# Step-size weights on ACT's queue, and some forty units moved in the engines' orders, in a four-stage transformer kernel on 8 cores

**Profiler page.** One profiled execution on the slowest core, in us unless ns is written; L12 is line 12 of the kernel. 1 busy time (PEld: TensorE's weight loads), 2 busy tenths in 40 slices (PEclk: granted clock), 3 DMA queues, 4 the chain that ended last, 5 costly groups with the idle time before them and its releaser, 6 DMA issues.

```text
span 247.3 us, 4876 instructions; the slowest of 8 cores (245.3 to 247.3 us)
## 1 busy us (share of the span) xinstructions
PE 215.4 (87%) x1832; PEld 152.6 (62%) x1832; DVE 168.5 (68%) x374; ACT 181.2 (73%) x448; POOL 82.2 (33%) x107
## 2 busy tenths in 40 slices
...
GB/s 120 221 364 334 226 3 16 113 95 3 0 32 1 0 4 0 3 93 0 3 8 3 0 3 0 19 8 67 65 3 0 3 51 16 0 86 7 0 1 42
DMA packets 4715, 12.43 MB, mean 50 GB/s; under 512 B 643, under 2 KB 2644, under 8 KB 4436
## 3 DMA queue, kind: packets, MB, share of 16 engines
...
## 4 chain that ended last, share of the span: by engine, by line
PE 57%; DVE 21%; ACT 15%; issue 3%; DMA 1%; POOL 1%; SPq 0%; DVEq 0%; ACTq 0%
PE psum L578 9%; DVE neg_max L1284 9%; PE psum L913 6%; PE psum L1003 4%; PE psum L983 3%; PE psum L970 3%; PE psum L879 3%; PE psum L917 3%; DVE area L1189 3%; PE psum L760 2%; PE psum L680 2%; PE psum L949 2%; ACT area L1632 2%; PE psum L864 2%; PE psum L774 2%
## 5 line engine op out<-in xcount | busy, mean ns | idle before, releaser
L578 PE MATMUL psum<-early,area 128*128 128x128 f32 x198 | 30.1, 284 | 1.4 <-DVE area L1306 1.0
L1873 POOL TENSOR_TENSOR area<-area 128x512 f32<-128x512 f32 x8 | 10.2, 1275 | 60.3 <-DVE area L1336 60.3
L1632 ACT ACTIVATE area<-psum 128x1024 f32<-128x1024 f32 (+1 forms) x24 | 20.7, 879 | 12.5 <-PE psum L864 9.5
L578 PEld LDWEIGHTS psum<-early,area 128*128 128x128 f32 x198 | 23.0, 145 | 9.9 <-issue 4.2
L1867 POOL TENSOR_TENSOR area<-area 128x512 f32<-128x512 f32 x16 | 20.1, 1267 | 10.7 <-DVE area L1189 5.0
L1284 DVE TENSOR_REDUCE neg_max<-psum 128x2 f32<-128x768 f32 (+3 forms) x22 | 23.1, 1119 | 0.2 <-PE psum L839 0.2
L657 PE MATMUL psum<-bc_parts,bcst 96*128 96x256 bf16 x64 | 13.9, 334 | 7.3 <-ACT area L1541 4.7
L1416 ACT ACT_TABLE_LOAD x15 | 19.2, 1283 | 1.0 <-PEq L2072 0.7
L1852 POOL TENSOR_SCALAR staged_scales<-staged_scales 128x128 f32<-128x128 f32 x1 | 0.5, 527 | 56.3 <-DMA staged_tab<-in_tab_window 56.3
L1686 ACT ACTIVATE area<-psum,lmax 128x128 f32<-128x128 f32 x64 | 18.0, 387 | 0.1
L680 PE MATMUL psum<-area,early 128*128 128x256 f32 x64 | 17.4, 400 | 0.0
(11 more groups left out here) (270 smaller groups left out, 588.2 us busy)
## 6 DMA issues: line engine op xcount, KB each, us to landing
...
```

Source lines behind the costliest of these rows:

```text
L578: ins = nc.tensor.transpose(ps[:, j * 128:(j + 1) * 128], src[:, j * 128:(j + 1) * 128], ident)
L1632: fn(head_probs(g, jk).rearrange("p i e n -> p e i n"), ps, ACT.Exp).then_inc(sem("exps"), 1)
```

**Timings so far.**

| what | value |
| --- | --- |
| median time of 3 runs | 249.88 us (249.81 to 249.99) |
| time of the profiled execution | 249.11 us |
| span of its slowest core (core 5) | 247.3 us |
| spans of the 8 cores | 245.3 to 247.3 us |
| mean granted TensorE clock of the cores | 0.953 to 0.998 |
| PE busy | 215.4 us (87%) |
| ACT busy | 181.2 us (73%) |
| DVE busy | 168.5 us (68%) |
| POOL busy | 82.2 us (33%) |
| chain that ended last | PE 57%, DVE 21%, ACT 15%, issue 3%, DMA 1% |

**Computes.**

```python
x = L0_attn_x                                            # (8, 512, 128)
x = x + _layernorm(_L0_attn_ref(_layernorm(x), ...))     # selective scan (s6), gated attention
x = x + _layernorm(_L0_ffn_ref(_layernorm(x), ...))      # silu(x @ wg.T) * (x @ wu.T) @ wd.T, hidden 384
x = x + _layernorm(_L1_attn_ref(_layernorm(x), ...))     # causal attention, 16 heads of 8
x = x + _layernorm(_L1_ffn_ref(_layernorm(x), ...))      # 2 layers: window attention, 8 heads of 64, and gelu feed-forward
...
# the part that the moved weights feed
x_dbl = u @ xproj_w.T
dt, Bm, Cm = jnp.split(x_dbl, [DT_RANK, DT_RANK + DSTATE], axis=-1)
dt = jax.nn.softplus(dt @ dt_w.T + dt_b)
A = -jnp.exp(A_log)
def step(h, inp):
    dt_t, B_t, C_t, u_t = inp
    dA = jnp.exp(dt_t[..., None] * A)
    h = dA * h + (dt_t * u_t)[..., None] * B_t[:, None, :]
    return (h, jnp.einsum('bdn,bn->bd', h, C_t))
```

**Modification.** The transfer of the step-size weights (8 rows of `wts`, 8 KB) is issued by ACT, as its first unit, instead of by SP behind two other transfers. In the orders some forty of 909 units stand a few places earlier or later. Where PE's order changed, the PSUM banks were assigned anew, so nearly all numbers behind @ differ. Among the moves: `1.xrT` and `0.bc_mid` ahead of `0.sp_inv` on ACT, `2.skip` ahead of `1.dtu` and `1.sp_sum` ahead of `1.bc_rest` on DVE, `1.centre` ahead of `1.dbu.1` on POOL, `0.probs_turn` behind `1.r_in` and `2.centre_products` ahead of `1.h_out` on PE. The arithmetic is the same.

```diff
 def preparation():
 
-    return [("DVE", "offsets"), ("POOL", "zeros")] + [("SP", "fetch", i) for i in range(len(FETCHES))] + [
+    return [("DVE", "offsets"), ("POOL", "zeros")] + [("ACT", "fetch_dt")] + [("SP", "fetch", i) for i in range(len(FETCHES)) if FETCHES[i] != "wts_dt"] + [
...
 ORDER = {
     "PE": """
-        2.dt_fold@1 0.xr_turn@0 0.dt@7 0.bc@0 1.xr_turn@2 0.da_room@5 1.dt@4 1.bc@3 0.b_spread.1@7 0.c_spread.1@2 1.da_room@0 0.b_spread.0@4
...
-        1.b_spread.6@5 1.c_spread.2@6 1.c_spread.5@2 0.y_sum.7 1.y_sum.1 1.c_spread.3@6 1.y_sum.2 1.c_spread.4@7 1.b_spread.7@6 0.z_in@5 1.y_sum.3
-        1.c_spread.7@7 0.score_base@5 1.c_spread.6@6 1.y_sum.4 0.scores 0.r_in@2 1.y_sum.5 0.u_in@6 1.y_sum.6 1.y_sum.7 1.v@5 0.probs_turn@7 1.z_in@0
-        1.r_in@1 1.score_base@3 1.scores 0.av@4 0.h_out@0 2.mix_products@2 1.u_in@7 1.probs_turn@1 1.av@3 2.shift_products@4 1.h_out@5
-        2.centre_products@6 0.fx_turn@7 0.f_gate.0@0 0.f_gate.2@7 0.f_gate.1@1 0.f_up.1@3 0.f_up.0@2 0.f_up.2@5 0.f_down@7 1.fx_turn@0 1.f_gate.1@1
...
+        2.dt_fold@0 0.xr_turn@1 0.dt@0 0.bc@1 1.xr_turn@2 0.da_room@3 1.dt@2 1.bc@0 0.b_spread.1@1 0.c_spread.1@5 1.da_room@6 0.b_spread.0@2
...
+        1.b_spread.6@3 1.c_spread.2@2 1.c_spread.5@4 0.y_sum.7 1.y_sum.1 1.c_spread.3@2 1.y_sum.2 1.c_spread.4@0 1.b_spread.7@2 0.z_in@3 1.y_sum.3
+        1.c_spread.7@0 0.score_base@3 1.c_spread.6@2 1.y_sum.4 0.scores 0.r_in@4 1.y_sum.5 0.u_in@2 1.y_sum.6 1.y_sum.7 1.v@0 1.z_in@1 1.r_in@3
+        0.probs_turn@5 1.score_base@6 1.scores 0.av@7 0.h_out@7 2.mix_products@0 1.u_in@6 1.probs_turn@5 1.av@6 2.centre_products@7
+        2.shift_products@5 1.h_out@6 0.fx_turn@0 0.f_gate.0@0 0.f_gate.2@4 0.f_gate.1@3 0.f_up.2@2 0.f_up.1@6 0.f_up.0@4 0.f_down@7 1.fx_turn@6
...
     "DVE": """
-        2.offsets 0.ln_stats.0 0.xr 2.dt_folded 1.ln_stats.0 1.xr 0.normed.0 0.sp_relu 0.bc_rest 0.sp_1pe 0.sp_sum 0.sp_rest 0.bc_low 0.dt_sum 0.dtu
-        1.sp_relu 1.bc_rest 1.sp_1pe 1.sp_sum 1.bc_low 1.sp_rest 1.dt_sum 1.dtu 0.scan.2 0.scan.3 2.skip 1.normed.0 0.scan.0 0.scan.1 0.hc.1 0.hc.0
+        2.offsets 0.ln_stats.0 0.xr 2.dt_folded 1.ln_stats.0 1.xr 0.bc_rest 0.normed.0 0.sp_relu 0.sp_1pe 0.sp_sum 0.sp_rest 0.dt_sum 0.bc_low 0.dtu
+        1.sp_1pe 1.sp_relu 1.sp_sum 1.bc_rest 1.bc_low 1.sp_rest 1.dt_sum 2.skip 1.dtu 0.scan.2 0.scan.3 1.normed.0 0.scan.0 0.scan.1 0.hc.1 0.hc.0
...
     "ACT": """
-        0.rms 0.xrT 1.rms 0.ln_rstd.0 0.sp_abs 0.sp_exp 0.bc_high 0.sp_ln 0.sp_inv 1.xrT 0.bc_mid 2.decay 1.ln_rstd.0 1.sp_abs 1.sp_exp 1.bc_high
...
+        2.fetch_dt 0.rms 0.xrT 1.rms 0.ln_rstd.0 0.sp_abs 0.sp_exp 0.bc_high 0.sp_ln 1.xrT 0.bc_mid 0.sp_inv 2.decay 1.ln_rstd.0 1.sp_abs 1.sp_exp
...
     "POOL": """
-        2.zeros 2.bias_split 0.dbu.1 0.dbu.0 1.dbu.1 0.dbu.2 1.centre 0.dbu.3 1.dbu.0 0.dbu.4 0.dbu.5 1.dbu.2 2.halved 1.dbu.3 0.dbu.6 0.dbu.7 1.dbu.4
...
+        2.zeros 2.bias_split 0.dbu.1 0.dbu.0 1.centre 1.dbu.1 0.dbu.2 1.dbu.0 0.dbu.3 0.dbu.4 0.dbu.5 1.dbu.2 2.halved 1.dbu.3 0.dbu.6 0.dbu.7
...
     "SP": """
-        0.load 2.fetch.2 2.fetch.1 1.load 2.fetch.3 2.fetch.4 2.fetch.8 2.fetch.5 2.fetch.0 2.fetch.6 2.fetch.7 2.fetch.10 2.fetch.9 2.fetch.11 2.fetch.12
...
+        0.load 2.fetch.2 1.load 2.fetch.3 2.fetch.4 2.fetch.8 2.fetch.5 2.fetch.0 2.fetch.6 2.fetch.7 2.fetch.10 2.fetch.9 2.fetch.11 2.fetch.12
...
+                def fetch_dt():
+                    a, b = WTS_PARTS["wts_dt"]
+                    eng.dma_start(wts[0:RANK, a:b], wts_d[0:RANK, a:b]).then_inc(sem("fetched_wts_dt"), 16)
```

More of the change, by code:

```diff
@@ L187 @@
[L187 to L214, removed]
@@ L215 @@
-        0.g_in.1.0@2 0.g_in.1.2@1 1.l_out.1.1@0 0.a_in.1.1@1 0.a_in.1.2@7 1.f_centre.1@0 0.a_in.1.0@6 1.f_var.1@7 0.f_out.1@1 1.g_in.1.2@0
-        1.g_in.1.1@2 1.g_in.1.0@3 1.a_in.1.2@0 1.a_in.1.1@2 1.a_in.1.0@7 1.f_out.1@0
+        2.dt_fold@0 0.xr_turn@1 0.dt@0 0.bc@1 1.xr_turn@2 0.da_room@3 1.dt@2 1.bc@0 0.b_spread.1@1 0.c_spread.1@5 1.da_room@6 0.b_spread.0@2
+        0.b_spread.4@1 0.b_spread.2@0 1.b_spread.1@2 1.b_spread.0@2 0.c_spread.0@0 0.b_spread.3@2 1.c_spread.1@5 0.y_sum.0@0 0.b_spread.5@5
@@ new lines @@
+        1.b_spread.2@1 1.b_spread.3@2 0.c_spread.2@5 0.y_sum.1 1.b_spread.4@5 0.c_spread.3@2 0.y_sum.2 1.c_spread.0@1 0.c_spread.4@2 0.y_sum.3
+        0.b_spread.7@5 0.b_spread.6@2 1.b_spread.5@5 0.c_spread.5@1 0.y_sum.4 0.c_spread.6@2 0.v@5 0.y_sum.5 1.y_sum.0@1 0.c_spread.7@2 0.y_sum.6
+        1.b_spread.6@3 1.c_spread.2@2 1.c_spread.5@4 0.y_sum.7 1.y_sum.1 1.c_spread.3@2 1.y_sum.2 1.c_spread.4@0 1.b_spread.7@2 0.z_in@3 1.y_sum.3
+        1.c_spread.7@0 0.score_base@3 1.c_spread.6@2 1.y_sum.4 0.scores 0.r_in@4 1.y_sum.5 0.u_in@2 1.y_sum.6 1.y_sum.7 1.v@0 1.z_in@1 1.r_in@3
@@ new lines @@
+        0.probs_turn@5 1.score_base@6 1.scores 0.av@7 0.h_out@7 2.mix_products@0 1.u_in@6 1.probs_turn@5 1.av@6 2.centre_products@7
+        2.shift_products@5 1.h_out@6 0.fx_turn@0 0.f_gate.0@0 0.f_gate.2@4 0.f_gate.1@3 0.f_up.2@2 0.f_up.1@6 0.f_up.0@4 0.f_down@7 1.fx_turn@6
+        1.f_gate.1@6 1.f_gate.0@7 1.f_gate.2@4 1.f_up.0@3 0.ax_turn@2 1.f_up.2@0 1.f_up.1@1 0.k_in@2 0.q_in@4 1.f_down@3 0.select_queries.2@4
+        0.v_in@1 0.select_keys.1@2 0.select_keys.2@0 0.select_keys.0@3 0.select_queries.1@2 0.select_keys.3@0 1.ax_turn@3 0.row_scores.1.2@4
@@ new lines @@
+        1.k_in@3 0.select_queries.0@0 0.row_scores.1.1@6 1.q_in@1 0.select_queries.3@2 0.row_scores.0.0@3 1.select_keys.2@0 0.row_scores.1.0@6
+        0.row_scores.1.3@1 1.select_queries.1@5 0.row_scores.0.1@3 1.v_in@0 1.select_keys.1@5 1.select_queries.2@6 1.select_keys.0@0
+        1.select_queries.3@7 1.select_keys.3@1 1.select_queries.0@6 0.max_turn@5 1.row_scores.0.3@2 1.row_scores.1.7@4 1.row_scores.1.0@0
+        1.row_scores.0.7@2 1.row_scores.0.4@6 1.row_scores.1.3@4 1.row_scores.1.6@0 0.pair_scores.0.0@2 1.row_scores.1.5@6 0.pair_scores.0.1@0
@@ new lines @@
+        1.row_scores.1.1@2 1.row_scores.0.2@4 1.row_scores.0.6@0 0.pair_scores.1.0@6 0.head_values.0.0@4 0.head_values.0.1 1.row_scores.0.1@0
+        1.row_scores.0.5@6 1.row_scores.1.2@4 0.pair_scores.2.0@2 1.row_scores.1.4@0 0.pair_scores.1.1@6 1.row_scores.0.0@2 0.pair_scores.3.0@4
+        0.head_values.1.0@6 0.head_values.1.1 0.o_turn.0@7 0.pair_scores.3.1@2 1.max_turn@0 0.head_values.3.0@1 0.head_values.2.0@7
+        0.pair_scores.2.1@4 0.head_values.3.1 0.head_values.2.1 0.o_turn.1@0 0.o_turn.2@7 0.o_turn.3@1 1.pair_scores.0.0@4 0.ao_turn@7
@@ new lines @@
+        1.pair_scores.0.2@0 0.heads_out@7 1.pair_scores.1.1@4 1.pair_scores.0.1@0 1.head_values.0.0@6 1.pair_scores.0.3@2 1.head_values.0.1
+        1.head_values.0.2 1.pair_scores.1.2@0 1.pair_scores.1.0@2 0.y_turn@7 1.head_values.0.3 1.pair_scores.1.3@4 0.lqk_in.0.0.1@7
+        1.head_values.1.0@2 1.head_values.1.1 1.pair_scores.2.1@0 1.head_values.1.2 1.head_values.1.3 0.lqk_in.0.0.0@7 1.pair_scores.2.0@0
+        1.pair_scores.2.2@4 0.lqk_in.0.1.1@6 1.pair_scores.2.3@0 0.lqk_in.0.1.0@3 1.head_values.2.0@2 1.head_values.2.1 1.pair_scores.3.0@4
@@ new lines @@
+        1.o_turn.0@7 1.head_values.2.2 1.pair_scores.3.1@0 1.head_values.3.0@5 1.head_values.2.3 1.pair_scores.3.2@6 1.pair_scores.3.3@0
+        1.head_values.3.1 1.o_turn.1@4 1.head_values.3.2 1.head_values.3.3 1.o_turn.2@4 1.o_turn.3@5 0.lq_turn.0.0@0 0.lk_turn.0.0@4 1.ao_turn@5
+        0.lq_turn.0.1@0 1.heads_out@5 0.lv_in.0.0@4 0.lk_turn.0.1@1 0.l_scores.0.0@6 0.l_scores.0.1@0 1.y_turn@5 1.lqk_in.0.0.1@5 1.lqk_in.0.0.0@4
+        1.lqk_in.0.1.0@7 0.lp_turn.0.0.1@2 1.lv_in.0.1@3 0.lp_turn.0.0.0@6 0.lv_in.0.1@2 1.lqk_in.0.1.1@4 0.l_values.0.0@5 0.lp_turn.0.1.1@1
@@ new lines @@
+        1.lv_in.0.0@2 1.lq_turn.0.0@7 1.lk_turn.0.0@0 0.lp_turn.0.1.0@1 0.lo_turn.0.0@4 1.l_scores.0.0@5 0.l_values.0.1@1 0.l_out.0.0@0
+        1.lq_turn.0.1@7 0.lo_turn.0.1@6 1.lk_turn.0.1@1 1.lp_turn.0.0.1@5 1.lp_turn.0.0.0@2 0.l_out.0.1@6 1.l_scores.0.1@3 0.f_centre.0@0
+        0.f_var.0@2 1.l_values.0.0@5 1.lp_turn.0.1.0@7 0.a_in.0.0@0 0.g_in.0.2@3 1.lp_turn.0.1.1@6 0.a_in.0.1@5 0.a_in.0.2@4 0.g_in.0.0@2
+        0.g_in.0.1@3 1.lo_turn.0.0@4 1.l_values.0.1@6 0.f_out.0@5 1.l_out.0.0@6 1.lo_turn.0.1@7 0.lqk_in.1.0.1@5 1.l_out.0.1@7 0.lqk_in.1.0.0@6
@@ new lines @@
+        1.f_centre.0@7 0.lv_in.1.1@4 1.f_var.0@5 0.lqk_in.1.1.0@0 0.lqk_in.1.1.1@6 0.lv_in.1.0@5 1.g_in.0.1@7 1.a_in.0.2@4 1.a_in.0.1@3 1.g_in.0.2@2
+        1.g_in.0.0@6 1.a_in.0.0@1 0.lq_turn.1.0@2 0.lk_turn.1.0@7 1.f_out.0@6 0.l_scores.1.0@1 1.lqk_in.1.0.1@0 1.lqk_in.1.0.0@7 0.lk_turn.1.1@6
+        1.lqk_in.1.1.0@5 0.lq_turn.1.1@3 1.lv_in.1.1@6 0.lp_turn.1.0.1@2 0.l_scores.1.1@3 0.lp_turn.1.0.0@7 1.lqk_in.1.1.1@2 1.lv_in.1.0@1
+        0.l_values.1.0@4 1.lk_turn.1.0@2 1.lq_turn.1.0@3 0.lp_turn.1.1.1@7 0.lp_turn.1.1.0@0 0.lo_turn.1.0@2 1.l_scores.1.0@3 0.l_out.1.0@7
@@ new lines @@
+        0.l_values.1.1@0 1.lq_turn.1.1@2 1.lk_turn.1.1@7 1.lp_turn.1.0.1@4 0.lo_turn.1.1@0 1.l_scores.1.1@1 1.lp_turn.1.0.0@3 0.l_out.1.1@0
```

(49 more changed lines are left out.)

39 lines of the change are left out of this document (22 added, 17 removed).

**After the run.** Change in run time: +0.17%.

The changed kernel took 250.25 us, the median of 20 runs, against 249.82 us for the kernel before on the same chip: a ratio of 1.0017, with an interval from 1.001 to 1.0025. The change made the kernel slower, by 0.42 us. Of several kernels a few executions took 264 to 274 us, with some cores at a lower granted clock; the medians include them, the ratios leave them out.

The account below looks back on a forecast made before the run. The prediction took the start to be bound by a chain over the step-size weights, which delays PE's transpose of the normed input. Sum: 249.88 - 0.6 (head) - 0.1 (moves) = 249.2 us, range 247.8 to 250.5 us.

Parts of the forecast that it names:

- The wait at the head: Kernel start: PE's fold of late step-size weights holds the transpose back 0.74 us; earlier transfer on ACT's queue saves 0.6 us.
- The overlap behind it: Next long stretch: vector engine busy 25.49 of 26 us, so the earlier start of the scans is carried on, not lost.
- The term for the rest: Moved units, looked at between 50 and 80 us: better order of PE's waits, sum of the moves 0.1 us saved.
- The slow side: 50 to 80 us: longer PE waits, granted clock down longer, 1.5 us at risk, 250.7 us; slower by over 0.2%: 0.20.

**Why the prediction was wrong.**

The prediction was 249.2 us, faster by 0.27%; measured was 250.25 us, slower by 0.17%. Point by point:

**The wait at the head: PE, which works in order, folds the late step-size weights and so holds the transpose of the normed input back by 0.74 us; the transfer on ACT's queue saves 0.6 us of it. Right in the mechanism, and near in size.** With the transfer moved alone the kernel took 248.77 us, 0.72 us less than the kernel before beside it (ratio 0.9971, 0.996 to 0.9983). The first step-size product came 0.75 us earlier on the average of the cores. One part was off without harm: the weights were said to land near 3.8 us, and PE began the fold at 2.80 us, where it had been 4.87 us.

**The overlap behind it: the gain is carried to the end, as the vector engine is busy for 25.49 of the 26 us from 24 to 50 us. The gain was carried; that the full vector engine is the reason was not tested.** In the changed kernel the first step-size product stood 0.49 us ahead and the score products at 48 us still 0.50 us ahead; in the kernel with the transfer alone 0.75 us at the head became 0.72 us in the time.

**The term for the rest: the moved units together, with the new PSUM banks that came with them, save 0.1 us. Wrong, and this is the step that failed.** Together they cost 0.72 + 0.42 = 1.14 us. Stepping from the kernel before to the changed one through the kernels that were run, each step being the difference of two ratios times 249.82 us:

| step | ratio | worth |
| --- | --- | --- |
| kernel before | 1 | |
| transfer alone | 0.9971 | -0.72 us |
| and all other moves, without the centring products' move and the new banks after 191 us | 0.9948 | -0.57 us |
| and the centring products ahead of 1.h_out | 0.9973 | +0.62 us |
| and the new banks after 191 us: the changed kernel | 1.0017 | +1.10 us |

The second and third steps are the least certain. Formed from the medians alone, two of the ratios are 0.9962 in place of 0.9948 and 0.9982 in place of 0.9973, and the four steps become -0.73, -0.22, +0.49 and +0.89 us.

The main cause of the slower time is the last row: the new PSUM banks that PE's products take from 191 us to the end. With those banks alone put back, the changed kernel took 249.04 us (0.9973, 0.9963 to 0.9983) in place of 250.25 us; with those banks alone put into the kernel before, that took 250.68 us against 249.5 us (1.0041, 1.0025 to 1.0057). In every core of every kernel with the new banks PE waits 1.02 us ahead of the attention-value product 0.l_values.1.0, and in no core of one without them. That product was given banks 4 and 5, and bank 4 was still being read: ScalarE's eight exponentials of 0.l_scores.1.1 started at 212.06 us, their first half ended near 213.15 us, PE went on at 213.41 us. Bank 5 had been read to the end at 212.03 us. In banks 1 and 2 the same product started at once. That it is this bank which PE waited for is read from these times and from the plan of the banks; the runs changed all banks after 191 us together, and not this one alone.

The Trainium skill, "PSUM — Partial Sum Buffer", section "PSUM bank collisions raise a hardware error", says to guard PSUM with semaphores by bank and quadrant, or more simply by bank, and not by address. The kernel guards by bank, and here the guard cost 1.02 us. These runs do not tell the two kinds of guard apart, since the new product writes columns that ScalarE was still reading.

The prediction had named the banks, but looked for their price only between 50 and 80 us, where PE's idle time and its low clock stood out in the sums. The stretch at the end, where PE is busy for 31.96 of the 32 us from 208 to 240 us and one wait of 1 us is paid in full, was not looked at. PE's order in the changed kernel, which gives the bank of each unit, has 0.l_scores.1.1@3, two banks wide, four places ahead of 0.l_values.1.0@4.

**The slow side: the new order and banks turn waits of PE between 50 and 80 us into longer ones, and the granted clock stays down for longer, 250.7 us. Its time is nearer to the measured one, but by luck: the larger loss lay elsewhere.** For the smaller loss it was right in the clock. With only the centring products put back behind 1.h_out the changed kernel took 249.5 us (ratio 0.9997 against 1.0017), so their move cost about 0.5 us. The six gate products behind it took 2.94 us at a granted clock of 0.50, against 1.58 us at 1.00 with the products put back. They did not wait longer, as the slow side had it: on the core that was compared they started 0.76 us earlier and ended 0.60 us later. The slow side was sized at 1.5 us, and by itself the 0.5 us would not have taken back the gain.

**What stays open.** The remaining moves, some forty units on four engines, look like a gain of 0.57 us, but the intervals of the two ratios meet (0.996 to 0.9983 and 0.9929 to 0.9968), they come from two chips, and no run isolated any of these moves. The step of the centring products is 0.62 us by one pair of kernels, whose intervals meet too, and 0.5 us by the other, whose intervals are apart by 0.0001. The kernel with the transfer alone also issued the second half of the input 0.54 us earlier, and that was not separated.
